# Ternary weight rounding done in the transposed layout, in six units spread over the first two batches

### Which function is being tuned?

```python
def ternary_quant(w_fp32, g=64):
    w = w_fp32.astype(jnp.bfloat16)
    w_g = w.reshape(-1, g)
    scale = jnp.clip(jnp.mean(jnp.abs(w_g), axis=-1, keepdims=True), 1e-08, None)
    q = jnp.clip(jnp.round(w_g / scale), -1, 1)
    w_hat = (q * scale).reshape(w.shape)
    return w + jax.lax.stop_gradient(w_hat - w)

mod = (silu(c) @ wmod).reshape(8, 6, 1, 256)          # sa, ca, ga, sb, cb, gb
h = layernorm(x) * (1 + ca) + sa
q, k, v, a, g = split(h @ w_in.T, 5)                  # w_in (1280, 256)
q = q * rsqrt(mean(q * q over a head of 16) + eps)
k, a = tanh(k), clip(sigmoid(a + 2.0), 0.6, 0.9995)
memory = recurrence over tokens, in chunks of 64, of a and k * v
y = sigmoid(g) * (q * memory) + (1 - sigmoid(g)) * v
x = x + ga * (y @ w_out.T)
h = layernorm(x) * (1 + cb) + sb
gate, up = split(h @ ternary_quant(w_gate_up).T, 2)   # w_gate_up (2048, 256)
hid = silu(gate) * up
x = x + gb * (rms_norm(hid) @ ternary_quant(w_proj).T)  # w_proj (256, 1024)
```

### What does the change do?

The six units are the four quarters of w_gate_up and the two halves of w_proj. PE transposes the raw fp32 weights of a unit first (`turn_unit`). ACT rounds them to bf16 and doubles their magnitudes (`round_unit`). A matmul with a block matrix gives half the mean of the doubled magnitudes of each group, that is the scale, already spread over the group (`mean_unit`), and ACT copies it to SBUF (`scale_unit`). DVE clamps, compares, multiplies, sets the sign and subtracts (`ternary`); the last addition is made on PE, in PSUM, by two matmuls with the identity for each half (`sum_unit`), and ACT stores the result (`store_unit`). The scales are gathered for their maximum by 32 small matmuls (`gather_scales`). The calls are placed one by one among the projections of batches 0 and 1 and the first FFN; all ten projection tiles of batch 1 now come before the turning of batch 0's second norm. POOL's part in rounding w_proj goes away. The second batch of x is loaded ahead of w_proj.

The diff, cut: removed lines are left out where a function is replaced as a whole (the old ones stand above), and so are the layouts in SBUF. The new `evacuate` and `project_tile` are the bodies of the old loops over tiles.

```diff
             sp.dma_start(wraw[:, 0:WU].rearrange("p (n m) -> p n m", m=D),
                          w_gate_up.rearrange("(n p) m -> p n m", p=P)).then_inc(wu_in, 16)
+            sp.dma_start(x_all[:, 1], x[1].rearrange("(n p) m -> p n m", p=P)).then_inc(x_in[1], 16)
             sp.dma_start(wraw[:, WU:].rearrange("p (n m) -> p n m", m=HID),
                          w_proj.rearrange("(n p) m -> p n m", p=P)).then_inc(wp_in, 16)
...
+        UNITS = (0, 2, 1, 3, 4, 5)
+        TERN_AT, SUM_AT = (1, 3), (3, 5)
+        TARGET_BANKS = (rows, rows, turn, turn, rows, rows)
...
+            def round_unit(u, banks):
+                act.wait_ge(wraw_ps, u + 1)
+                for k in range(2):
+                    act.activation(w_bf[u][:, k * S:(k + 1) * S], banks[k][:, :], ACT.Copy).then_inc(wbf_ok, 1)
+                act.wait_ge(wbf_ok, 2 * u + 2)
+                act.activation(wmag[u], w_bf[u], ACT.Abs, scale=2.0).then_inc(wmag_ok, 1)
+            def scale_unit(u, banks):
+                act.wait_ge(wmean_ps, u + 1)
+                for k in range(2):
+                    ins = act.activation(wscale[u][:, k * S:(k + 1) * S], banks[k][:, :], ACT.Copy)
+                ins.then_inc(wscale_ok, 1)
+            def store_unit(u):
+                act.wait_ge(wsum_ps, u + 1)
+                for k in range(2):
+                    ins = act.activation(unit_target(u, k), TARGET_BANKS[u][k][:, :], ACT.Copy)
+                ins.then_inc(wT_ok, 1)
...
-                    if first and m == WU_AT:
-                        weight_banks(2, 4)
-                    if first and m == WP_AT:
-                        weight_banks(4, 6)
+                    if first and m == 0:
+                        scale_unit(5, turn)
+                    if first and m in SUM_AT:
+                        store_unit(4 + SUM_AT.index(m))
...
             mod_rows(1)
-            act.wait_ge(wu_in, 16)
-            for n in range(2):
-                w = weights(2 * n * NQ, 2 * NQ)
-                round_weights(wb[:, w], wraw[:, w], wbu_ok)
-            projections(0)
+            act.wait_ge(cols_ok, 2)
+            take_projection_scales(0)
+            for n in range(NM):
+                evacuate(0, n)
+                if n == 3:
+                    round_unit(0, rows)
+                elif n == 6:
+                    round_unit(1, rows)
+            scale_unit(0, ring[2:4])
+            scale_unit(1, turn)
+            query_ms(0)
+            modulate1(1)
             mod_rows(2)
-            act.wait_ge(wp_in, 16)
-            round_weights(wb[:, WU:], wraw[:, WU:], wbp_ok)
-            act.wait_ge(wbp_ok, 1)
-            act.wait_ge(gscale_ok, 4)
-            query_ms(0)
-            doubled(wmag[:, weights(QUARTERS[0] * NQ, NQ)], weights(QUARTERS[0] * NQ, NQ))
-            modulate1(1)
-            spread_scales(QUARTERS[0])
+            round_unit(2, ring[0:2])
+            scale_unit(2, rows)
             act.wait_ge(wout_ps, 1)
-            act.activation(woutT[:, :, :].rearrange("p c m -> p (c m)"), ring[0][:, :], ACT.Copy, scale=0.5).then_inc(woutT_ok, 1)
+            act.activation(woutT[:, :, :].rearrange("p c m -> p (c m)"), ring[2][:, :], ACT.Copy, scale=0.5).then_inc(woutT_ok, 1)
+            round_unit(3, turn)
+            take_projection_scales(1)
             query_widen(0)
-            for q in QUARTERS[1:]:
-                doubled(wmag[:, weights(q * NQ, NQ)], weights(q * NQ, NQ))
-                spread_scales(q)
-            doubled(wtern_p[:, :], slice(WU, WU + WP))
-            weight_banks(0, 1)
+            for n in range(4):
+                evacuate(1, n)
+            scale_unit(3, rows)
+            for n in range(4, 6):
+                evacuate(1, n)
+            store_unit(0)
+            for n in range(6, 8):
+                evacuate(1, n)
+            store_unit(1)
+            store_unit(2)
+            for n in range(8, NM):
+                evacuate(1, n)
+            act.wait_ge(gc_ok, 2)
+            act.wait_ge(peaks_ps, 2)
+            round_unit(4, rows)
+            store_unit(3)
+            act.wait_ge(cols_ok, 2 + NC)
+            act.activation(now_f[:, 0:2 * NC], cols_f[:, 0, 0:2 * NC], ACT.Copy).then_inc(nowf_first, 1)
+            act.wait_ge(nowf_first, 1)
+            act.wait_ge(t2_ps, 1)
+            for h in range(NC):
+                modulate_half(h, h2, h2_hi, now_f, h2_act)
+            scale_unit(4, rows)
+            round_unit(5, rows)
             act.wait_ge(cols_ok, 2 + NC + 1)
-            take(now_f, cols_f, 0, nowf_ok)
-            projections(1, 0)
-            weight_banks(1, 2)
+            act.activation(now_f[:, 2 * NC:], cols_f[:, 0, 2 * NC:], ACT.Copy).then_inc(nowf_ok, 1)
+            act.wait_ge(nowf_ok, 1)
             ffn(0, 1, 2, first=True)
...
+            def ternary(u):
+                w, mag, scl = w_bf[u], wmag[u], wscale[u]
+                dve.wait_ge(wscale_ok, u + 1)
+                link(dve.tensor_scalar(scl, scl, SCALE_MIN, None, ALU.max))
+                link(dve.tensor_tensor(mag, mag, scl, ALU.is_gt))
+                link(dve.tensor_tensor(mag, mag, scl, ALU.mult))
+                link(dve.scalar_tensor_tensor(mag.bitcast(i32), w.bitcast(i32), SIGNS, mag.bitcast(i32),
                                               ALU.bitwise_and, ALU.bitwise_or))
+                dve.tensor_tensor(mag, mag, w, ALU.subtract).then_inc(tern_ok, 1)
...
-                    if first and m == 0:
-                        ternary_quarter(3)
                     if first and m == LN_AT:
                         first_ln(following)
-                    if first and m == WP_AT - 2:
-                        dve.wait_ge(large_p, 2)
-                        signed_ternary(wtern_p[:, :], slice(WU, WU + WP), wtern_p[:, :])
+                    if first and m in TERN_AT:
+                        ternary(4 + TERN_AT.index(m))
...
-            for n in range(2):
-                dve.wait_ge(wbu_ok, n + 1)
-                for q in range(2 * n, 2 * n + 2):
-                    group_scales(q * NQ, NQ)
-            dve.wait_ge(gscale_ok, 4)
-            dve.tensor_reduce(w_peak[:, :], gscale[:, 0:NG_U], AX.X, ALU.max).then_inc(wpk_ok, 1)
+            def peak_of_scales():
+                dve.wait_ge(scales_ps, 1)
+                dve.tensor_reduce(w_peak[:, :], ring[0][:, 0:64], AX.X, ALU.max).then_inc(wpk_ok, 1)
+            recurrence_prefix(0)
             dve.wait_ge(x_in[1], 16)
             first_ln(1)
-            recurrence_prefix(0)
-            normalise(0, 1, xn1)
             recurrence(0)
-            query_seed(0)
             for h in range(NC):
                 gate_half(0, h)
+            normalise(0, 1, xn1)
+            query_seed(0)
+            ternary(0)
+            ternary(1)
+            low_parts(1, h1, h1_hi, h1_lo, h1_act, h1_ok)
             dve.wait_ge(mod_ok, 3)
             modulation_peaks(1)
-            dve.wait_ge(wbp_ok, 1)
-            group_scales(NG_U, NG_P)
-            low_parts(1, h1, h1_hi, h1_lo, h1_act, h1_ok)
+            ternary(2)
             modulation_powers(1)
             for h in range(NC):
                 dve.tensor_tensor(cols_f[:, :, h], modT[:, 6 + h], s2, ALU.mult)
                 dve.tensor_tensor(cols_f[:, :, NC + h], modT[:, 4 + h], s2, ALU.mult).then_inc(cols_ok, 1)
-            scale_peak()
             query_scale(0)
             dve.wait_ge(gates_in[0], 16)
             dve.wait_ge(woutT_ok, 1)
             gate_weights(0)
             combine(0)
-            ternary_quarter(0)
-            first_residual(0, (0,))
-            mag_p = wtern_p[:, :].rearrange("p (g e) -> p g e", e=GROUP)
-            dve.wait_ge(gscale_ok, 5)
-            dve.wait_ge(doubled_ok, 5)
-            dve.tensor_tensor(mag_p, mag_p, gscale[:, NG_U:].unsqueeze(2).to_broadcast([P, NG_P, GROUP]),
-                              ALU.is_gt).then_inc(large_p, 1)
-            first_residual(0, (1,))
+            ternary(3)
+            first_residual(0)
+            second_ln(0)
+            recurrence_prefix(1, range(1))
+            normalise(1, 0, xn2)
+            peak_of_scales()
+            recurrence_prefix(1, range(1, NC))
+            scale_peak()
+            low_parts(0, h2, h2_hi, h2_lo, h2_act, h2_ok, range(1))
+            key_value(1)
+            low_parts(0, h2, h2_hi, h2_lo, h2_act, h2_ok, range(1, NC))
             hidden_powers()
-            second_ln(0)
-            recurrence_prefix(1)
-            normalise(1, 0, xn2)
-            ternary_quarter(1)
-            low_parts(0, h2, h2_hi, h2_lo, h2_act, h2_ok)
-            recurrence(1)
-            ternary_quarter(2)
+            for h in range(NC):
+                memory_scan(1, h)
             for b in range(2, B):
                 dve.wait_ge(x_in[b], 16)
             ffn_tiles(0, 1, 2, first=True)
...
+            def turn_unit(u, banks):
+                n = UNITS[u]
+                pe.wait_ge(wu_in if n < 4 else wp_in, 16)
+                for k in range(2):
```

(156 more changed lines are left out.)

161 lines of the change are left out of this document (45 added, 116 removed).

### What did one profiled run look like?

One profiled execution on the slowest core, in us unless ns is written; L12 is line 12 of the kernel. 1 busy time (PEld: TensorE's weight loads), 2 busy tenths in 40 slices (PEclk: granted clock), 3 DMA queues, 4 the chain that ended last, 5 costly groups with the idle time before them and its releaser, 6 DMA issues.

```text
span 433.9 us, 6877 instructions
## 1 busy us (share of the span) xinstructions
PE 389.3 (90%) x2309; PEld 244.3 (56%) x2309; DVE 375.4 (87%) x823; ACT 227.6 (52%) x367; POOL 114.3 (26%) x162
## 2 busy tenths in 40 slices
PE   2898267785899999999999999999999999999997
PEld 0534253342595558554865577556845595557656
DVE  3989999799988898889888998799889977898874
ACT  1688544455524772377428651764267624770460
POOL 1031804025022141406050604051313312151300
PEclk9899559699999999999999999999999999999999
DMA  7992020000001000100010001000010001000011
GB/s 279 373 318 98 0 97 2 1 0 2 0 2 49 2 0 2 48 0 0 0 48 0 0 0 48 0 0 0 0 48 0 0 0 51 0 0 2 15 35 49
DMA packets 13553, 17.02 MB, mean 39 GB/s; under 512 B 456, under 2 KB 12256, under 8 KB 13280
## 3 DMA queue, kind: packets, MB, share of 16 engines
q1 hardware_dynamic: 13536, 16.80, 11.4%
HBM read 12.59 MB, written 4.21 MB: 39 GB/s over the span
## 4 chain that ended last, share of the span: by engine, by line
PE 60%; DVE 27%; issue 7%; ACT 3%; DMA 1%; POOL 1%; POOLq 0%; DVEq 0%; SPq 0%; ACTq 0%
PE ring L1098 19%; PE ring L1145 17%; PE rows L1161 8%; PE ring L1128 5%; PE ring L1154 5%; PE turn L1067 3%; DVE hidden_all L771 2%; PE rows L1108 2%; DVE wraw L764 2%; DVE gsum L842 2%; DVE stats L644 1%; DMA recur<-in_L_attn_w_in_dram 1%; DVE wout_ga L746 1%; DVE xn L667 1%; DVE recur L688 1%
## 5 line engine op out<-in xcount | busy, mean ns | idle before, releaser
L1145 PE MATMUL ring<-ffn_in,wguT 128*128 128x512 f16 x512 | 113.9, 379 | 4.4 <-DVE wraw L764 2.6
L1145 PEld LDWEIGHTS ring<-ffn_in,wguT 128*128 128x128 bf16 x512 | 49.5, 99 | 63.8 <-issue 5.8
L1098 PE MATMUL ring<-h_hi,win_hi 128*128 128x512 f16 x160 | 61.7, 386 | 1.1 <-DVE h_lo L675 1.0
L1098 PE MATMUL ring<-h_lo,win_hi 128*128 128x512 f16 x160 | 61.5, 384 | 0.0
L1098 PE MATMUL ring<-h_hi,win_lo 128*128 128x512 f16 x160 | 61.4, 384 | 0.0
L1161 PE MATMUL rows<-wprojT,hidden_all 128*128 128x256 bf16 x480 | 56.4, 273 | 3.0 <-DVE hidden_all L771 3.0
L495 ACT ACTIVATE wraw<-ring,now_f 128x512 f32<-128x512 f32 x64 | 43.9, 686 | 27.1 <-PE ring L1145 27.1
L764 DVE SCALAR_TENSOR_TENSOR wraw<-ring,now_f,wraw 128x512 f32<-128x512 f32 x64 | 47.5, 742 | 5.7 <-PE ring L1145 4.9
L1161 PEld LDWEIGHTS rows<-wprojT,hidden_all 128*128 128x128 f16 x480 | 46.4, 98 | 10.4 <-DVE hidden_all L771 5.3
L771 DVE TENSOR_TENSOR hidden_all<-wraw,hidden_all 128x512 f16<-128x512 f32 x64 | 45.6, 712 | 0.3
L501 ACT ACTIVATE hidden_all<-wraw 128x512 f16<-128x512 f32 x64 | 39.9, 623 | 4.8 <-DVE wraw L764 4.7
(11 more groups left out here) (175 smaller groups left out, 667.0 us busy)
## 6 DMA issues: line engine op xcount, KB each, us to landing
x_all<-in_L_attn_x_dram SPq DMA_DIRECT2D x8, 512.0 KB, 9.9
out_dram<-x_all SPq DMA_DIRECT2D x7, 512.0 KB, 2.9
wraw<-in_L_ffn_w_gate_up_dram SPq DMA_DIRECT2D x1, 2048.0 KB, 13.9
gates<-gate_rows_dram SPq DMA_DIRECT2D x2, 1024.0 KB, 6.1
ffn_in<-in_L_wmod_dram SPq DMA_DIRECT2D x3, 512.0 KB, 8.4
recur<-in_L_attn_w_in_dram SPq DMA_DIRECT2D x1, 1280.0 KB, 6.1
wraw<-in_L_ffn_w_proj_dram SPq DMA_DIRECT2D x1, 1024.0 KB, 15.8
wprojT<-in_L_attn_w_out_dram SPq DMA_DIRECT2D x1, 256.0 KB, 9.3
```

What stands on the lines that cost most here:

```text
L1098: mm = pe.matmul(ring[n % 4][:, :], w, r[:, h, :], start=(k == 0), stop=(k == 5))
L1145: mm = pe.matmul(ring[2 * ((m + 1) % 2) + which][:, :], wguT[:, h, at:at + P], r[:, h, :], start=(k == 0), stop=(k == 3))
```

### What were the times without the change?

| | before |
|---|---|
| median of 3 executions | 435.69 us (434.88 to 825.24) |
| profiled execution: time, span | 435.59 us, 433.9 us |
| PE busy | 389.3 us, 90% |
| DVE busy | 375.4 us, 87% |
| ACT busy | 227.6 us, 52% |
| POOL busy | 114.3 us, 26% |
| mean granted clock of PE | 0.963 of full speed |

### What was expected?

The prediction took DVE to bound the kernel ahead of the loop. 12.5 us less DVE work minus 5 us of new waits gave 7.5 us, hence 428.0 us, with a range of 421.5 to 437.0 us.

### Faster or slower?

The edit saved 0.8% of the run time.

The new kernel takes 431.9 us (median of 20 executions, 430.05 to 435.05 us) where the kernel before takes 435.59 us (median of 20). The ratio is 0.992, with a 95% interval of 0.9902 to 0.9938: faster by 3.7 us, about half of the 7.7 us that were forecast. Ratios leave out executions that took over 1.5% longer than the fastest of the same kernel, such as one of the kernel before at 825.24 us.

The account below looks back on a forecast made before the run.

Parts of the forecast that it names:

- DVE is the bound, and it loses 12 to 13 us on the chain: Ahead of the loop, DVE makes up nearly all the chain from 25 to 120 us and loses 12 to 13 us.
- The terms that the forecast lists: DVE loses 7.1, 2.2, 2.8, 2.3 and 3.0 us of work and gains six clamps of about 0.4 us each.
- 4 to 6 us of new waits on DVE: Ahead of the first FFN, DVE waits 4 to 6 us more for PE and for ACT's queue.
- The output projection comes behind eight tiles: Batch 0's output projection follows eight tiles of 2.6 us instead of 1.3 us, which costs 10 us.
- way to no gain: PE stays at half clock from 50 to 80 us, costing 10 us; the time is about 438 us.
- The first hidden tile near 87 us, and a first FFN shorter by 1 us: First hidden tile moves from 93.94 us to near 87 us; the first FFN gets about 1 us shorter.
- work term: DVE's work on the chain ahead of the loop falls by 12 to 13 us, entered as 12.5 us.
- the sum of 7.5 us: For the whole kernel, 12.5 us less DVE work minus 5 us of new waits gives 7.5 us gained.

Follow-up runs that it names:

- a second reordering: New kernel with output projection and second norm's turn earlier, units 4 and 5 moved clear of the second FFN tile: 430.44 us, ratio 0.9857 to the kernel before.

### Why was the prediction right in direction and wrong in size?

The direction was right, the size was not: 428.0 us were forecast, 7.7 us less, and 431.9 us came, 3.7 us less.

The main cause of what was measured: DVE lost 10.7 us of work between 22 us and the first down projection, but only 3.5 us of it arrived there, because from 24 to 93 us the chain of waits (the pieces of work each of which had to wait for the one before) ran through PE and ACT and no longer through DVE, part of it with PE at half clock. DVE's idle time in that stretch rose from 5.97 to 13.18 us.

- **"DVE is the bound, and it loses 12 to 13 us on the chain."** The bound was right for the kernel before: with POOL's multiplication for w_proj cut to one of 32 groups it took 431.16 us instead of 435.27 us. The loss was 10.7 us. The terms that the forecast lists add up to 15.0 us, 17.4 us that go less 2.4 us of clamps, and not to 12 to 13; they give 12.7 us only without the 2.3 us comparison for w_proj, in whose place the new kernel compares and multiplies on DVE in 2.8 us. Beyond that, one of the passes over a unit took 0.79 us on average instead of 0.69 us, and a clamp 0.46 us; the rest of the difference is not traced to single operations.
- **"4 to 6 us of new waits on DVE."** This is the step that failed. 7.2 us were measured, and the number is not all of it: the step treats waits as a toll on a chain that stays on DVE, with PE's and ACT's new work fitted into their idle time. That work stood on the chain instead: of the 33.05 us from batch 1's first projection tile to the first FFN matmul, 24.8 us were PE and 7.8 us ACT. What counted was PE's queue, ten projection tiles, the sums of the units, a turn and the gathering of scales, one behind the other, and ACT's rounding behind it. On that stretch little of DVE's saving arrives: with about 5 us more of work taken from DVE ahead of the first residual, the first hidden tile came at 90.53 us instead of 90.57 us, and the time was about 1 us less at a like clock. With a third of batch 1's projection work taken from PE, 3.3 us, the time was 429.46 us, and 2 to 3 us less than the new kernel at a like clock.
- **"The output projection comes behind eight tiles."** The forecast priced this in its way to no gain, by PE at half clock. It did come behind eight tiles, the last of them at full clock: DVE waited 4.4 us for it. But the wait is a symptom. With the output projection moved ahead of two tiles the time did not change (432.43 us against 432.17 us), and DVE waited 3.6 us for the gathering at the end of the same queue.
- **"The first hidden tile near 87 us, and a first FFN shorter by 1 us."** DVE's first operation on the FFN's hidden values came at 90.57 us, and from there to the first down projection it took 23.7 us, as before (93.94 to 117.76 us, 23.8 us). The FFN also limits what a better order can bring: with the work ahead of it reordered the first hidden tile came at 82.78 us, 7.8 us earlier, but only 2.4 us of this reached the first down projection, as DVE then waited 4.8 us at once for the last two units.
- **The clock.** The forecast prices it in the way to no gain, at 10 us, and has no term for it in its sum, though it notes 0.50 of full speed. With 27 idle matmuls, whose results nobody reads, in three of PE's waits and the order unchanged, the median was 430.38 us instead of 432.17 us. In the profiled execution of that run, in which the clock never fell, DVE's idle time up to the first down projection was 3.75 us above that of the kernel before instead of 7.2 us, the first hidden tile came at 87.27 us and the first down projection 7.3 us earlier than before. So about 3.5 of the 7.2 us of new waits hang on PE's clock in these two executions, and with the clock held the forecast's 87 us and its 7.5 us nearly come out. That is partly luck: the sum had no price of its own for the clock, its work term was too large, and the kernel before, whose clock was as low as 0.50, was not run with idle matmuls. That the clock falls behind waits in which PE stands idle is also what the Trainium skill describes ("TensorE: Matmul & The Clock Gate", section "HAM oscillation — how this bites in real kernels"); the trace agrees, with 0.57 of full speed from 50 to 54 us behind a wait of 2.2 us, and 0.58 from 84 to 88 us behind one of 3.4 us.

Of the 4.0 us that are missing from the sum of 7.5 us, 1.8 us are thus work that DVE did not lose and 2.2 us are waits. By the medians, holding the clock gives 1.8 us back, by intervals that just overlap. What else could be gained lies in the order of PE's and ACT's queues and in the first FFN; a second reordering reached 427.4 us in its best execution, with a median of 429.43 us, and which of the waits on ACT holds the rest stays open. As for POOL's multiplication: done by DVE in the kernel before, it brought the first hidden tile 4.9 us forward, but 3.8 us of this went again in the first FFN, and the time was 434.05 us.

### What carries over to other kernels?

When work leaves the engine that bounds a stage, first lay out the queues of the engines that take it over and find the point at which they become the chain; the gain ends there, and only then are waits to be counted. A long wait in the new trace is a candidate, not a cause: move it, and see whether another takes its place. And an engine whose granted clock fell behind its waits, as PE's did here, should not be left to wait on the new chain: in this kernel idle matmuls in three of PE's waits gave 1.8 us by the medians without any other change of the work, and 22 more of them in the first FFN, which DVE holds, gave no gain that could be shown.

### What did the runs show of the hardware?

- The clock makes groups of times, not a spread: 20 executions of the new kernel lie at 430.05 to 430.50 us, 431.73 to 433.76 us and 434.83 to 435.05 us, at mean granted clocks of 0.991, 0.983 and 0.975. Executions of one kernel are to be compared at one clock; between kernels with another order the mean clock is no measure, as it matters where it falls: at 0.975 to 0.976 the kernel before took 433.7 to 433.9 us, and the new kernel 434.8 to 435.1 us.
- A DVE operation on 128 x 8 elements took 3.01 us while POOL multiplied 128 x 2048 elements for 3.61 us, and 0.17 us without it. The Trainium skill says that DVE and POOL share a pair of SBUF ports, held by one of them for a whole instruction ("SBUF — State Buffer", section "SBUF: two separate sides"); the trace agrees, as the operation ended with POOL's, at 69.0 us.
